# Cross-attention with a ternary feed-forward layer: where the ternary weights, the k split and ScalarE's row sums are computed

## What was changed

The ternary weights are two comparisons on VectorE: `w < -mean/2` written to the f16 tile in g = 0, and `(w > mean/2) - that` in g = 1. ScalarE's L707 is gone. The scaled k is first written as f32 to a new SBUF tile `kn` (`k_scaled`), its high part is a copy from there to f16, and its low part one subtraction over 512 columns in place of four over 128. ScalarE writes its row sums into PSUM bank TM in the loop and behind it, and so waits for their last reader; the row maxima go to SBUF, and the two constants in PSUM are gone, since the operations take immediate numbers. ScalarE's rounding constants are immediate too. The order within VectorE's lists changes.

```diff
+        kn = sb("kn", [P, GW])
-        smax_sb = sb("smax", [P, 2, HG])
+        smax = sb("smax", [P, 2, HG])
...
-        c_psum = TPf[:, 16:16 + 2 * HG].rearrange("p (s h) -> p s h", s=2)
-        smax_ps = TPf[:, 0:2 * HG].rearrange("p (s h) -> p s h", s=2)
+        kss_ps = TPf[:, 0:2 * HG].rearrange("p (s h) -> p s h", s=2)
+        psm_ps = TPf[:, 32:32 + 2 * HG].rearrange("p (s h) -> p s h", s=2)
...
+        def kss_of(b, s):
+            return kss[:, s, :] if first(b) else kss_ps[:, s, :]
+        def psm_of(b, s):
+            return psm[:, s, :] if first(b) else psm_ps[:, s, :]
...
             # ScalarE
-            def ffn_round(b, g):
-                if not isinstance(b, int) and g == 0:
-                    c = bass.ds((b - 2) * FW, FW)
-                    act.wait_ge(wscl_ok, 1)
-                    act.activation(stage[:, c], stage[:, c], ACT.Identity,
-                                   scale=winv[:, bass.ds(b - 2, 1)], bias=roundc[:, 0:1]).then_inc(wr_ok, 1)
...
             def exponentials(b, g):
                     need(act, nb_ok, b, g, AT_X)
+                    if not first(b) and live(b, g, 1):
+                        need(act, kse_ok, b, g, 1)
...
-                                             bias=nbias[:, s, h:h + 1], accum_out=psm[:, s, h:h + 1])
+                                             bias=nbias[:, s, h:h + 1], accum_out=psm_of(b, s)[:, h:h + 1])
...
             def k_squares(b, g):
+                    if not first(b):
+                        need(act, pss_ok, b, g, AT_X)
...
-                        ins = act.activation(kjunk[:, c], KB[s][:, c], ACT.Square, accum_out=kss[:, s, h:h + 1])
+                        ins = act.activation(kjunk[:, c], KB[s][:, c], ACT.Square, accum_out=kss_of(b, s)[:, h:h + 1])
...
-                    act.activation(fxr[:, s, :], fx[:, s, :], ACT.Identity, scale=xsc[:, r, :],
-                                   bias=roundc[:, 0:1]).then_inc(f_xr, 1)
+                    act.activation(fxr[:, s, :], fx[:, s, :], ACT.Copy, scale=xsc[:, r, :],
+                                   bias=ROUND).then_inc(f_xr, 1)
...
             # VectorE
-                    if isinstance(b, int) and (b < 2 or now(b, g) >= FFN_AT + AT_GU):
-                        dve.tensor_scalar(pss[:, s, :], psm[:, s, :], 1.0 / P_SCALE, None,
-                                          ALU.mult).then_inc(pss_ok, 1)
-                    else:
-                        dve.tensor_tensor(pss[:, s, :], psm[:, s, :], c_psum[:, 0, :], ALU.mult).then_inc(pss_ok, 1)
+                    dve.tensor_scalar(pss[:, s, :], psm_of(b, s), 1.0 / P_SCALE, None, ALU.mult).then_inc(pss_ok, 1)
...
-            def k_high(b, g):
+            def k_scaled(b, g):
                 if live(b, g, 1):
                     s, r = (g - 1) % 2, (g - 1) % 4
                     need(dve, root_ok, b, g, 1)
+                    need(dve, klo_ok, b, g, 1, 1)
+                    dve.tensor_tensor(heads(kn[:, :]), heads(KB[s]), spread(rkq[:, r, 0:HG], D),
+                                      ALU.mult).then_inc(kn_ok, 1)
+
+            def k_high(b, g):
+                if live(b, g, 1):
+                    s = (g - 1) % 2
+                    need(dve, kn_ok, b, g, 1)
                     need_dma(dve, kT_in[s], b, g, 1, 2)
-                    dve.tensor_tensor(heads(khl[:, s, 0, :]), heads(KB[s]), spread(rkq[:, r, 0:HG], D),
-                                      ALU.mult).then_inc(khi_ok, 1)
+                    dve.tensor_copy(khl[:, s, 0, :], kn[:, :]).then_inc(khi_ok, 1)
...
-                    dve.tensor_reduce(smax_of(b, s), heads(SB), axis=AX_X, op=ALU.max).then_inc(smax_ok, 1)
+                    dve.tensor_reduce(smax[:, s, :], heads(SB), axis=AX_X, op=ALU.max).then_inc(smax_ok, 1)
...
             def biases(b, g):
-                    dve.scalar_tensor_tensor(out=nbias[:, s, :], in0=smax_of(b, s), scalar=-1.0,
+                    dve.scalar_tensor_tensor(out=nbias[:, s, :], in0=smax[:, s, :], scalar=-1.0,
                                              in1=rkq[:, r, HG:2 * HG], op0=ALU.mult, op1=ALU.mult).then_inc(nb_ok, 1)
...
             def k_low(b, g):
-                    for h in range(HG):
-                        c = slice(h * D, (h + 1) * D)
-                        ins = dve.scalar_tensor_tensor(out=khl[:, s, 1, c], in0=KB[s][:, c],
-                                                       scalar=rkq[:, r, h:h + 1], in1=khl[:, s, 0, c],
-                                                       op0=ALU.mult, op1=ALU.subtract)
-                    ins.then_inc(klo_ok, 1)
+                    dve.tensor_tensor(khl[:, s, 1, :], kn[:, :], khl[:, s, 0, :], ALU.subtract).then_inc(klo_ok, 1)
...
             def ffn_ternary(b, g):
-                if not isinstance(b, int) and g == 3:
+                if not isinstance(b, int) and g == 1:
                     c = bass.ds((b - 2) * FW, FW)
-                    dve.wait_ge(wcl_ok, b - 1)
-                    dve.tensor_scalar(tern[:, c], stage[:, c], 1.0, None, ALU.min).then_inc(wc_ok, 1)
-
-            def ffn_clamp(b, g):
-                if not isinstance(b, int) and g == 2:
+                    dve.wait_ge(wneg_ok, b - 1)
+                    dve.scalar_tensor_tensor(out=tern[:, c], in0=stage[:, c], scalar=whalf[:, 0, bass.ds(b - 2, 1)],
+                                             in1=tern[:, c], op0=ALU.is_gt, op1=ALU.subtract).then_inc(wc_ok, 1)
+
+            def ffn_negative(b, g):
+                if not isinstance(b, int) and g == 0:
                     c = bass.ds((b - 2) * FW, FW)
-                    dve.wait_ge(wr_ok, b - 1)
-                    dve.tensor_scalar(stage[:, c], stage[:, c], -ROUND, -1.0, ALU.add, ALU.max).then_inc(wcl_ok, 1)
+                    dve.wait_ge(wscl_ok, 2)
+                    dve.tensor_scalar(tern[:, c], stage[:, c], whalf[:, 1, bass.ds(b - 2, 1)], None,
+                                      ALU.is_lt).then_inc(wneg_ok, 1)
...
             def step(b, g):
                 x1_stats(b, g)
                 p_sums(b, g)
                 q_norm(b, g)
-                k_high(b, g)
+                k_scaled(b, g)
                 p_reciprocal(b, g)
                 row_max(b, g)
                 q_low(b, g)
+                k_high(b, g)
                 k_norm(b, g)
                 biases(b, g)
                 k_low(b, g)
+                ffn_negative(b, g)
                 ffn_ternary(b, g)
-                ffn_clamp(b, g)
                 residual(b, g)
                 p_high(b, g)
                 o_low(b, g)
```

More of the change, by code:

```diff
@@ L168, in build_program, with first @@
         KB = (KQ[:, 0:GW], TKf)
-        c_psum = TPf[:, 16:16 + 2 * HG].rearrange("p (s h) -> p s h", s=2)
-        smax_ps = TPf[:, 0:2 * HG].rearrange("p (s h) -> p s h", s=2)
-        def smax_of(b, s):
-            return smax_sb[:, s, :] if isinstance(b, int) and b < 2 else smax_ps[:, s, :]
+        kss_ps = TPf[:, 0:2 * HG].rearrange("p (s h) -> p s h", s=2)
+        psm_ps = TPf[:, 32:32 + 2 * HG].rearrange("p (s h) -> p s h", s=2)
+        def first(b):
+            return isinstance(b, int) and b < 2
+        def kss_of(b, s):
+            return kss[:, s, :] if first(b) else kss_ps[:, s, :]
+        def psm_of(b, s):
+            return psm[:, s, :] if first(b) else psm_ps[:, s, :]
         A_banks = (OB, EB[:, :])
@@ L218, in build_program @@
         kse_ok = sem("kse_ok")
+        kn_ok = sem("kn_ok")
         khi_ok = sem("khi_ok")
@@ L248, in build_program @@
         wmean = sb("wmean", [P, 3])
-        cst_ok = sem("cst_ok")
-        winv = sb("winv", [P, F_CHUNKS])
+        whalf = sb("whalf", [P, 2, F_CHUNKS])
         wm127 = sb("wm127", [P, 3])
         rmse = sb("rmse", [P, 1])
-        roundc = sb("roundc", [P, 1])
-        nroundc = sb("nroundc", [P, 1])
         tern = raw[:, 0:3072].bitcast(F16)
@@ L284, in build_program @@
         wscl_ok = sem("wscl_ok")
-        wr_ok = sem("wr_ok")
-        wcl_ok = sem("wcl_ok")
+        wneg_ok = sem("wneg_ok")
         wc_ok = sem("wc_ok")
@@ L484, in _ @@
             pool.memset(ones_f[:, :], 1.0).then_inc(consts, 1)
-            pool.memset(roundc[:, :], ROUND).then_inc(consts, 1)
-            pool.memset(nroundc[:, :], -ROUND).then_inc(consts, 1)
             pool.memset(kqe[:, :, :], 1.0).then_inc(consts, 1)
@@ L492, in _ @@
                                    base=0, pattern=[[-1, P]], channel_multiplier=1).then_inc(consts, 1)
-            pool.wait_ge(consts, 9)
+            pool.wait_ge(consts, 7)
             def roots(lo, hi):
@@ L759, in A_outs, with psum_free @@
                 A_out(now(b, g))
+            def psum_free(b, g):
+                if now(b, g) == 2 * G - 1:
+                    act.wait_ge(hlo_ok, B // 2 - 1)
             def o_high(b, g):
@@ L788, in early @@
                 splits_at(b, g)
+                psum_free(b, g)
             def step(b, g):
-                ffn_round(b, g)
                 exponentials(b, g)
@@ L823, in ffn @@
```

(50 more changed lines are left out.)

## What the kernel has to compute

```python
def xattn(x, ctx):                       # x is layer-normalised first
    q, k, v = x @ Wq, ctx @ Wk, ctx @ Wv          # each split in 16 heads
    q, k = rmsnorm(q, gq), rmsnorm(k, gk)         # over the 128 of a head
    attn = softmax(q @ k.T / sqrt(128))
    return (attn @ v) @ Wo

def weight_quant(w):                     # ternary weights
    s = 1.0 / clip(mean(abs(w)), 1e-5)
    return clip(round(w * s), -1, 1) / s

def activation_quant(x):                 # rows rounded to -128 ... 127
    s = 127 / clip(max(abs(x), axis=-1), 1e-5)
    return clip(round(x * s), -128, 127) / s

def bit_linear(x, w): return activation_quant(x) @ weight_quant(w).T
def ffn(x):
    h = silu(bit_linear(x, w_gate)) * bit_linear(x, w_up)
    return bit_linear(rms_norm(h, ln_weight), w_down)

x = x + xattn(layernorm(x), ctx)
x = x + ffn(layernorm(x))
```

## Where the time went without the edit

| what | value |
|---|---|
| time, median of 3 runs | 469.64 us |
| the profiled execution: span | 469.0 us |
| its ScalarE busy | 432.5 us (92%) |
| its VectorE busy | 429.8 us (92%) |
| its TensorE busy | 405.0 us (86%) |
| its GpSimd busy | 390.4 us (83%) |
| hardware loop, about 98 to 345 us of the span | 12 turns of four steps |
| one turn, from a root on GpSimd (L551) to the same one of the next turn | 260.12 to 280.24 us: 20.12 us |

### One profiled run, no edit

How to read it: one execution, slowest core, us unless ns; L and a number is a source line. 1 busy time by engine, 2 the same in 40 slices (tenths; PEclk the granted TensorE clock), 3 DMA queues, 4 the chain that set the end, 5 groups by cost and what they waited for, 6 DMA issues and landing times.

```text
span 469.0 us, 14552 instructions
## 1 busy us (share of the span) xinstructions
PE 405.0 (86%) x4462; PEld 309.3 (66%) x4462; DVE 429.8 (92%) x1247; ACT 432.5 (92%) x1460; POOL 390.4 (83%) x362
## 2 busy tenths in 40 slices
PE   0257876899999999999999999999899779788885
PEld 0245755677787777777777787777787555546553
DVE  3899899899999999999999999999798868999995
ACT  3598999999999999999999999999999679999983
POOL 2037576799999999999999999999999966888882
PEclk9976999999999999999999999999999899999999
DMA  8941924256454454454454454454446542000011
GB/s 292 430 173 24 309 50 93 53 121 143 98 122 94 95 120 98 99 117 97 94 119 100 96 121 96 93 120 103 104 92 119 115 68 25 11 24 34 22 36 57
DMA packets 140238, 50.18 MB, mean 107 GB/s; under 512 B 135856, under 2 KB 137904, under 8 KB 139312
## 3 DMA queue, kind: packets, MB, share of 16 engines
q1 hardware_dynamic: 139920, 48.78, 42.3%
q10 hardware_dynamic: 288, 1.05, 0.6%
HBM read 14.16 MB, written 2.10 MB: 35 GB/s over the span
## 4 chain that ended last, share of the span: by engine, by line
ACT 43%; POOL 18%; issue 18%; DVE 14%; PE 4%; DMA 2%; ACTq 0%; POOLq 0%; SPq 0%; DVEq 0%
ACT work L717 14%; ACT kjunk L755 8%; ACT qhl L636 6%; ACT qshl L739 5%; POOL rkq L551 4%; ACT ohl L766 4%; POOL phl L563 3%; ACT work L741 3%; POOL work L541 2%; POOL stage L605 2%; POOL qshl L528 2%; DVE ham L1242 2%; DMA stage<-in_wqP 2%; POOL hrr L611 1%; DVE wqs L942 1%
## 5 line engine op out<-in xcount | busy, mean ns | idle before, releaser
L717 ACT ACTIVATE work<-SO,nbias,rkq 128x128 f32<-128x128 f32 x256 | 115.6, 484 | 2.0 <-DVE nbias L1093 2.0
L551 POOL TENSOR_TENSOR rkq<-kqe,negh 128x8 f32<-128x8 f32 x65 | 109.7, 1688 | 6.8 <-DVE kqe L1080 6.6
L379 PE MATMUL KQ<-hT,wqs 128*128 (+1 forms) x1536 | 100.9, 223 | 4.0 <-DVE qhl L1070 3.8
L379 PEld LDWEIGHTS KQ<-hT,wqs 128*128 128x128 f16 x1536 | 93.1, 100 | 10.7 <-issue 6.0
L528 POOL TENSOR_TENSOR qshl<-work,qshl 128x512 f16<-128x512 f32 x64 | 74.0, 1156 | 27.0 <-ACT work L741 26.9
L379 PE MATMUL EB<-As,ohl 128*128 128x256 f16 x768 | 95.6, 275 | 0.2 <-issue 0.2
L379 PEld LDWEIGHTS EB<-As,ohl 128*128 128x128 f16 x768 | 75.7, 99 | 22.9 <-issue 0.7
L563 POOL TENSOR_TENSOR phl<-work,phl 128x512 f16<-128x512 f32 x64 | 74.1, 1157 | 7.7 <-DVE phl L1154 5.9
L541 POOL TENSOR_TENSOR work<-work,rinv 128x512 f32<-128x512 f32 x64 | 66.5, 1039 | 7.3 <-DVE rinv L1038 7.2
L379 PEld LDWEIGHTS SO<-kT,qhl 128*128 128x128 f16 x768 | 43.9, 98 | 27.5 <-DMA kT<-khl 18.8
L379 PE MATMUL SO<-kT,qhl 128*128 128x128 f16 x768 | 53.7, 219 | 8.2 <-DMA kT<-khl 4.2
(11 more groups left out here) (162 smaller groups left out, 918.8 us busy)
## 6 DMA issues: line engine op xcount, KB each, us to landing
xs<-in_xP SPq DMA_DIRECT2D x4, 512.0 KB, 20.9
stage<-in_wqP SPq DMA_DIRECT2D x4, 512.0 KB, 10.6
wvo<-in_woP SPq DMA_DIRECT2D x1, 2048.0 KB, 17.8
out<-wqs SPq DMA_DIRECT2D x16, 128.0 KB, 1.7
raw<-in_ctxT ACTq DMA_DIRECT2D x1, 1024.0 KB, 6.5
wvo<-in_wvP SPq DMA_DIRECT2D x1, 1024.0 KB, 13.5
raw<-in_ctxP SPq DMA_DIRECT2D x1, 1024.0 KB, 19.8
kT<-khl SPq DMA_TRANSPOSE x64, 2.8
```

What stands on the lines that cost most here:

```text
L379: last = matmul(out, lhsT=left(i), rhs=right(j), start=start and n == 0, stop=stop and n == 2)
L551: pool.tensor_tensor(rkq[:, g % 4, :], kqe[:, g % 2, :], negh[:, 0:2 * HG], ALU.pow).then_inc(root_ok, 1)
L717: ins = act.activation(pe[:, s, c], SB[:, c], ACT.Exp, scale=rkq[:, (g - AT_X + 1) % 4, HG + h:HG + h + 1], bias=nbias[:, s, h:h + 1], acc ...
```

## Expected

ScalarE, GpSimd and VectorE nearly gapless in the loop; GpSimd's step 4.83 + 0.4 = 5.2 us makes 48 steps 250 us against 240, 10 us more, plus 2 us for biases and subtraction: 482 us, range 458 to 504.

## Measured

Change in run time: +8.0%.

The changed kernel takes 508.42 us (median of 4 runs, 506.71 to 508.85), against 470.51 us before: a ratio of 1.080, 95% interval 1.074 to 1.087. That is 38 us more, and slower.

The account below looks back on a forecast made before the run.

Parts of the forecast that it names:

- What bounds the kernel: In the loop, ScalarE, GpSimd and VectorE run almost without a gap: busy 120, 117.6 and 117.0 of 120 us.
- The mechanism: In each loop step, k's new copy waits for GpSimd's scaling of p or holds it; the root waits behind the copy.
- The sum: GpSimd's loop step becomes 4.83 + 0.4 = 5.2 us, 10 us more over 48 steps; with 2 us more, 482 us.
- an estimated 2 us: Biases and subtraction, with two SBUF inputs on VectorE, add an estimated 2 us to the whole time.
- The copy's own term: VectorE's new copy of k adds 0.4 us to each GpSimd step in the loop, 10 us over 48 steps.
- a worse case: If the copy waits for GpSimd's whole scaling of p, a step is up to 5.7 us, the time about 505 us.
- The way to the other side: Copy slips into a GpSimd gap: step stays 4.83 us, turn 19.3, time 460 us; faster by over 1%: chance 0.32.
- The tail: The part of the kernel behind the loop gains nothing that counts.

## Review

### Why the prediction was right in kind and wrong in size

The kernel became 38 us slower mainly because k is now split through an f32 tile in SBUF. That gives VectorE a copy and a subtraction in SBUF, and these and GpSimd's instructions hold each other up. Making both parts of k straight from PSUM again, nothing else, gave back 26 of the 38 us (508.4 to 482.2), though VectorE's list was no shorter for it.

**What bounds the kernel: right.** The prediction said that in the loop ScalarE, GpSimd and VectorE run almost without a gap, and counted what GpSimd loses in full. In mid loop they were busy for 120, 117.6 and 117.0 of 120 us, and 31 of the 38 us came from the loop: a turn of four steps went from 20.1 to 22.7 us.

**The mechanism: right.** It said that the new copy of k, SBUF to SBUF, would come while GpSimd scales p, that one would hold the other, and that GpSimd's root would stand behind the copy. (The root is GpSimd's instruction on eight columns that turns the norms of q and k into factors; k's norm is what it reads from VectorE.) In the trace the copy lasted 0.41 us when it started with the scaling, and then the scaling took 1.32 us in place of 1.04; it lasted 1.26 us when it came 0.07 us later, and the root then started 0.49 us after the scaling had ended. That this is a hold and not too much work is shown by two runs. With the low part of k from PSUM the kernel took 512.4 us; with the copy replaced too, by a product that reads PSUM and is 0.26 us more work in a step, it took 498.7. That is 13.7 us less, and 9.7 less than the changed kernel, for 0.69 us more of VectorE's own work in a step.

**The sum: the step that failed.** The forecast was GpSimd's step at 4.83 + 0.4 = 5.2 us from the copy alone, and "an estimated 2 us" in all for the biases and the subtraction: 482 us, range 458 to 504. A step of the loop took 5.68 us on average (5.63 in mid loop), and the kernel 508 us. The mis-sized term is those 2 us. The subtraction of two SBUF tiles started just ahead of the root and lengthened it from 1.70 to 2.13 us: 0.44 us in each step, 21 us over the 48 steps of the loop. (With the low part of k from PSUM, no subtraction there, the root was 1.70 us again.) The biases, whose row maxima now lie in SBUF, lasted 0.69 us on average in place of 0.16, and ScalarE's exponentials stood for them. The copy's own term was about right: GpSimd's scaling of p rose by 0.16 us on average, and GpSimd stood 0.13 us a step for k's norm, 0.29 us together where 0.4 had been put. The prediction also named a worse case, a step of up to 5.7 us and about 505 us, if the copy waits for the whole scaling. The measured step and time come near these figures, but that is luck: the copy waited so in one step of four, and the larger part came from the subtraction. The prediction missed that VectorE has three such operations close together there (copy, biases, subtraction), so that each lands on GpSimd, or is held by it, when the one before has got through.

**Why one can't be blamed alone.** Making the low part of k from PSUM, nothing else, freed the root (1.70 us) and cost 4 us net (512.4 us), since VectorE's list grew by 0.43 us and the copy, always held then, lasted 0.97 us on average in place of 0.65. Putting the row maxima back into PSUM and ScalarE's sums back into SBUF, nothing else, changed nothing clear of noise (509.7 us). Undoing the whole k split gave 482.2 us; undoing it and the placement of the maxima and sums gave 468.2 us. So the k split through f32 costs 26 us beside the new placement (508.4 against 482.2) and 41 us without it (509.7 against 468.2): it is the main cause. The placement costs 14 us once the k split is gone (482.2 against 468.2), and nothing that shows beside it (508.4 against 509.7). How the 14 us divide between the biases with two SBUF inputs and ScalarE's two new waits was not tried. With the k split undone the biases lasted 0.50 us and ScalarE stood 0.4 us a step for them; in the changed kernel the new wait for k's norm ended only 1.8 of the 47.3 us in which the exponentials stood. So the biases are the likelier part.

**The way to the other side: overrated.** The prediction gave 460 us if the copies slip by and ScalarE's rounding is saved, with a chance of a third. With the ternary comparisons and the immediate constants alone, and no copy at all, the kernel took 468.2 us: 0.5% under the kernel before. The forecast had put the whole of what a turn has above four plain steps, 0.8 us (20.12 against 19.3), down to ScalarE's rounding. Without it a turn in mid loop took 19.87 us, 0.25 less, and over 11 turns with the longer first one 0.1 less (20.11 to 20.02 us). In each turn one of GpSimd's operations on q still waited 0.25 us for ScalarE, and one root still lasted 1.80 us, as a copy on VectorE ran when it would have ended. GpSimd was busy for 118.3 and VectorE for 118.5 of 120 us, and VectorE spent 1.2 us a turn on comparisons where it had spent 0.8 on clamps. What each of these costs was not tried.

**The tail: right.** The feed-forward stage takes 79.4 us before and 79.2 after, whether the rounding constants are immediate or in a tile.

The Trainium skill, "SBUF — State Buffer", section "Who interferes with whom", says that VectorE's copies in a two-port mode contend with GpSimd for a shared pair of ports, where the one that issues first keeps the pair for the whole instruction, and that a VectorE instruction with two SBUF inputs contends with a GpSimd instruction that reads SBUF. The trace agrees for GpSimd's scaling of p: the copy ended 0.29 us after the scaling, 1.26 us long for 0.41, and the biases ended with it, 0.86 us long for 0.14. In one point the trace differs from the Trainium skill, and the measurement decides: the root does not keep VectorE out for its whole length. Before the change a copy of 0.41 us ran from 261.54 to 261.95 inside a root of 260.12 to 262.00, and in the kernel with the ternary comparisons alone a comparison with two SBUF inputs took its usual 0.74 us inside a root (254.26, inside 253.58 to 255.38).

### What to carry to other kernels

When GpSimd is nearly full, count VectorE's operations by where their inputs lie, before counting their nanoseconds: four operations that read k from PSUM (1.11 us together) were cheaper than a copy (0.41) and a subtraction (0.68) in SBUF, since the latter stopped GpSimd or were stopped by it in every step. Not every operation that reads SBUF does so: in the changed kernel a reciprocal of one SBUF tile, four columns wide, ran in 0.16 us in the midst of a GpSimd instruction (267.93 us, inside 266.96 to 268.12). A small operation whose length varies (0.14 or 0.86 us for four columns) and ends when an instruction of GpSimd ends is the sign of it in a trace. Where such operations follow one another, undoing one only moves the hold to the next, so undo them together. Moving them into the midst of GpSimd's long root, where the copy of p costs it nothing, is worth a try; no run here moved them there.

### What the runs showed of the hardware

ScalarE's exponentials with their sums written to PSUM start 0.40 us apart, with sums in SBUF 0.44; the read of the sum takes 189 ns in place of 230. The squares of k start 0.25 us apart with either.

A subtraction of two SBUF tiles that lasts 0.68 us and starts 0.02 us ahead of a root of eight columns on GpSimd delays that root by 0.5 us; a copy in the middle of the root does not lengthen it (1.64 us with one inside), unless it runs when the root would end: then the root ends with the copy, 0.05 us after it, at 1.88 us. A root with a copy in its middle, from the kernel before:

```profile
250.44 1.64 POOL L551 TENSOR_TENSOR rkq<-kqe,negh 128x8 f32<-128x8 f32 x1
...
251.10 0.41 DVE L1154 CAST phl<-work 128x512 f16<-128x512 f32 x1
```
